# Convolution opening on two queues in another order, and the last attention pair, squares, conversions and layer norms in another order

## The chip, the cores and the metric

The kernel runs on the 8 cores of one Trainium2 chip. Each core computes 2 of the 16 batch elements on its own; there is no exchange between cores. The metric is the device time in microseconds of the slowest core. A core has TensorE (matmuls; PE in the profile), VectorE (DVE), ScalarE (ACT), GpSimd (POOL) and SyncE (SP), each of which works through its own list of instructions in order and waits on semaphores for the others. Matmul results go to eight PSUM banks, everything else lies in SBUF, and DMAs bring data from HBM.

## The reference

For x of shape [16, 64, 2048] the reference computes, in float32:

1. Token stage: a 1-D convolution with 7 taps from 64 to 128 channels, a group norm over the whole element, an exact gelu, a depthwise convolution with 5 taps and stride 2 with bias, a pointwise 128 to 128 product, a second group norm and gelu. The result h is [128, 1024] per element, seen from here on as 128 tokens of 1024 features.
2. Attention: layer norm of h, products with Wq, Wk, Wv (1024 x 1024), rotary embedding, causal softmax over 128 tokens for 16 heads of 64, the product with V and with Wo, added to h.
3. Feed-forward with routed experts: layer norm; z = x A^T (512 values, 64 experts of rank 8); a router takes the 16 best of 64 scores per token and makes a softmax over them; z is multiplied by that gate; out = z B^T times 2, added to h.

## The kernel before

**Precision.** Most products are made from two float16 halves per operand, high and low (hi*hi, hi*lo, lo*hi), so each product is three matmuls. ScalarE makes the high half of a weight by a scaled copy (`high`, L441), and VectorE the low half from the raw piece and the high half (`low`, L1272). The scale of a weight matrix comes from the sum of its squares: ScalarE squares each raw piece with an accumulated sum (`square(piece)`, L463), TensorE adds over partitions (`total(...)`, L926), and VectorE turns that into a power of two (`one_scale`, L1262 to L1268). Weights come in 20 pieces of 128 x 2048 numbers (1 MB): V 0 to 3, K and Q 4 to 11, O 12 to 15, A 16 and 17, B 18 and 19. The convolution uses float32r operands in the same high and low way.

**The opening.** SyncE loads the first element's x in five pieces (`load_x(0, i)`, L371), then the pointwise weights, the parameters, the second element's x, constants and weight pieces. ScalarE's queue loads the taps `cw` in two parts: taps 0 to 2 and taps 3 to 6 (L568). The wait on a transfer is on a semaphore of its own. TensorE first runs 14 matmuls on zeros (`keep_warm`, L931). ScalarE makes the high taps (`weights_high`), the high halves of x in `pair` (`make_pair`) and a copy of them shifted by one column (`shift_pair`); VectorE makes the second copy of the high taps (L1427), then for each piece of x a copy and the low half (`split_x`, L1419 and L1143), and the low taps (`cwl_pair`). TensorE's `convolve_parts` (L730) needs the taps and the split x; `convolve_low` (L740) needs the low taps and the shifted pair. From the fourth block of each element VectorE makes the norm's statistics (`first_norm`, L1151), and TensorE's `average` waits for them.

**The attention's last pair.** The 16 heads go in 8 pairs. For pair j TensorE makes the scores, VectorE the row maxima (`maxima`, L1383), ScalarE the exponentials with their sums (`exps`, L551), VectorE the reciprocal (`invert`, L1393), GpSimd the division (`divide`, L429), TensorE the transpose (`transpose_p`, L884), ScalarE and VectorE the two halves of it (`pt_part`), TensorE the product with V (`weigh_v`, L710), ScalarE and VectorE its halves (`o_part`), and TensorE the product with O. `project_out(f, first, last)` adds the products of pairs first to last-1 into block f: f // 2 is the element and f % 2 the half of 512 features. Block f is complete at last = 8 and only then does VectorE's `residual` (L1408, L1411) read it.

**The feed-forward part.** After both halves of an element's residual VectorE makes mean and variance (`token_moments`), GpSimd the root, VectorE the norm (`layer_norm(t)`, L1240; t = 2 and 3 here), TensorE transposes it (`transpose_xn`, L783), and ScalarE and VectorE make the halves (`xt_part`). TensorE then makes the router's scores (`score_experts`), z (`expand`), transposes the gated z (`transpose_z`, L1078) and multiplies with B (`contract_high`, L1104 and L1105, `contract_low`, L1113, `contract_last`). VectorE takes the best 16 of the scores (`choose`, L1569 to L1577), ScalarE makes the exponentials (`gate_exps`), VectorE gates z (`gate_z`) and adds the result to h (`result`, L1603). `ab_weight` makes the low halves of A and B on VectorE, `a_weight` and `b_weight` the high halves on ScalarE.

All orders are written out by hand: each engine's block in the code is its own list, and the only links between lists are the semaphores.

Of the kernel before, what the change touches and what calls it, by code (L numbers as in the profile page):

```python
# [89 lines left out]
def audio_tower_kernel(nc, x, token_w, pointwise_w, par, w_all, router, const, out):  # L90
# [271 lines left out]
    with whole, attention_only, nc.Block("audio_tower") as block:  # L362

        @block.sync
        def _(sp):
# [19 lines left out]
            for i in range(len(x_in[0])):  # L385
                load_x(0, i)
            sp.dma_start(pw32, pointwise_w).then_inc(pw_in, 16)
# [51 lines left out]
        def _(act):  # L439
# [126 lines left out]
            for i in range(2):  # L566
                c = slice(W_CUT[i], W_CUT[i + 1])
                act.dma_start(cw[:, c], token_w[:, c]).then_inc(conv_w_in[i], 16)  # L568
# [8 lines left out]
            weights_high(0)  # L577
            weights_high(1)
            make_pair(0, 0)
            make_pair(0, 1)  # L580
            shift_pair(0, 0)
            shift_pair(0, 1)
            for i in range(2, len(x_in[0])):
                make_pair(0, i)
                shift_pair(0, i)
# [47 lines left out]
            for j in range(PAIRS):  # L633
# [17 lines left out]
                if j == 6:  # L651
                    o_weight(3)
            o_part(PAIRS - 2)
            pt_part(PAIRS - 1)
            o_part(PAIRS - 1)
            square(17)
            a_weight(0)
            a_weight(1)

# [12 lines left out]
            square(18)  # L672
            square(19)
            gate_exps(0)
            xt_part(B + 1, 0)
            xt_part(B + 1, 1)

# [6 lines left out]
            b_weight(0)  # L684
            zt_part(0)
            b_weight(1)
# [4 lines left out]
        def _(pe):  # L691
# [243 lines left out]
            keep_warm(bank(7), 14)  # L935
# [95 lines left out]
            transpose_p(PAIRS - 1)  # L1031
            project_out(0, 6, 7)
# [3 lines left out]
            total(a_total, A_PIECES, a_totalled, (rotated, 7))  # L1036
            project_out(2, 0, 4)
            project_out(0, 7, 8)
            project_out(1, 7, 8)
            project_out(2, 4, PAIRS)  # L1040
# [52 lines left out]
            def contract_high(b, half):  # L1093
# [3 lines left out]
                if (b, half) == (0, 0):  # L1097

                    pe.wait_ge(b_scaled, 1)
                    pe.wait_ge(bw_high, 2)  # L1100
                dst = ffn_ps[b][half]
                for k in range(ZC):
                    z, c = slice(k * P, (k + 1) * P), k * E + half * BLK
                    pe.matmul(dst, zt_hi[b][:, z], b_hi[:, c:c + BLK], start=k == 0, stop=False)  # L1104
                    pe.matmul(dst, zt_lo[b][:, z], b_hi[:, c:c + BLK], start=False, stop=False)  # L1105

            def contract_low(b, half):

                pe.wait_ge(bw_low, 2)
                dst = ffn_ps[b][half]  # L1110
                for k in range(ZC):
                    z, c = slice(k * P, (k + 1) * P), k * E + half * BLK
                    last = pe.matmul(dst, zt_hi[b][:, z], b_lo[:, c:c + BLK], start=False, stop=k == ZC - 1)  # L1113
# [3 lines left out]
            pe.wait_ge(a_scaled, 1)  # L1117
            transpose_xn(B)
            project_out(3, 0, PAIRS)
# [19 lines left out]
        def _(dve):  # L1139
# [284 lines left out]
            for i in range(2):  # L1424
# [253 lines left out]
```

## Time and profile before

| | us |
|---|---|
| median of 3 runs | 201.5 (200.96 to 202.44) |
| the profiled execution | 200.59 |
| its span, slowest core (core 3) | 198.8 |
| spans of the 8 cores | 197.2 to 198.8 |
| TensorE matmul busy | 183.5 (92%) |
| VectorE busy | 156.4 (79%) |
| ScalarE busy | 131.7 (66%) |
| GpSimd busy | 15.4 (8%) |

The slices of the span, 40 of about 5 us each; a digit is the busy share in tenths, PEclk the granted clock of TensorE in tenths of full speed:

```profile
PE   7779999999999999999999999998985939999894
DVE  1689797689789998989889888898770379888952
ACT  4799295987979968968958976958514078128100
PEclk9999999999999999999999999999998887999999
```

The span runs from a core's first to its last instruction; the time of the execution holds some 2 us more around it. "idle before <-X" in a row is the time for which the engine had nothing to do ahead of that instruction, and what released it.

### The profile page before, as it was taken

The page shows a single profiled execution, that of the slowest core. Times are in us where ns is not written, and L with a number is a line of the kernel's source. Part 1 is how long each engine was busy: PE and PEld are TensorE (multiplying, and loading weights), DVE is VectorE, ACT ScalarE, POOL GpSimd, SP SyncE. Part 2 cuts the span into 40 slices and gives each one's busy share as a digit, 9 for nine tenths or more (in the row PEclk, how much of TensorE's full clock was granted, in tenths as well). Part 3 has the DMA queues.
Part 4 walks back from the last instruction along what each step waited for, and adds up shares of the span by engine and source line. Part 5 has one row for each costly group of instructions (what it writes and reads, how often), then busy time and mean ns, then how long its engine had stood idle before and what let it go on. Part 6 is the DMA issues. An engine that isn't in the chain of part 4 may idle for free.

```text
span 198.8 us, 3280 instructions; the slowest of 8 cores (197.2 to 198.8 us)
## 1 busy us (share of the span) xinstructions
PE 183.5 (92%) x1243; PEld 120.2 (60%) x1243; DVE 156.4 (79%) x327; ACT 131.7 (66%) x193; POOL 15.4 (8%) x30
## 2 busy tenths in 40 slices
PE   7779999999999999999999999998985939999894
PEld 2468887777444467868868778773442425564353
DVE  1689797689789998989889888898770379888952
ACT  4799295987979968968958976958514078128100
POOL 1000101021310000001211201202100010100000
PEclk9999999999999999999999999999998887999999
DMA  4999991000999899555606426000000000000022
GB/s 57 205 328 337 321 315 59 0 2 0 244 265 320 232 284 307 157 127 185 186 30 211 129 86 211 5 0 0 0 3 0 0 0 2 3 0 0 3 106 106
DMA packets 4831, 23.97 MB, mean 121 GB/s; under 512 B 768, under 2 KB 1408, under 8 KB 2256
## 3 DMA queue, kind: packets, MB, share of 16 engines
q1 hardware_dynamic: 4656, 23.54, 39.6%
q10 hardware_dynamic: 160, 0.23, 0.8%
q8 instruction: 10, 0.16, 0.4%
q14 instruction: 5, 0.04, 0.1%
HBM read 22.72 MB, written 1.05 MB: 120 GB/s over the span
## 4 chain that ended last, share of the span: by engine, by line
PE 59%; DVE 25%; ACT 8%; issue 4%; DMA 3%; ACTq 0%; POOL 0%; DVEq 0%
PE banks L704 27%; PE banks L730 6%; DVE kq L1272 4%; ACT prob L551 4%; PE banks L740 4%; PE banks L802 4%; PE banks L818 3%; PE banks L809 3%; DVE vo_lo L1272 3%; DMA xn<-token_w 3%; DVE mx L1383 2%; PE banks L783 2%; DVE qk_lo L1143 2%; DVE qk L1368 2%; PE banks L856 2%
## 5 line engine op out<-in xcount | busy, mean ns | idle before, releaser
L704 PE MATMUL banks<-xt_hi,kq 128*128 128x256 f16 x256 | 45.4, 273 | 0.0
L463 ACT ACTIVATE square_out<-raw 128x2048 bf16<-128x2048 f32 x20 | 38.1, 1907 | 0.4
L704 PE MATMUL banks<-xt_lo,kq 128*128 128x256 f16 x128 | 34.9, 273 | 0.0
L441 ACT ACTIVATE kq<-raw,scl 128x2048 f16<-128x2048 f32 x12 | 23.9, 2002 | 13.1 <-DVEq L1325 10.5
L1272 DVE SCALAR_TENSOR_TENSOR kq<-raw,scl,kq 128x1024 f16<-128x1024 f32 (+1 forms) x20 | 29.7, 1491 | 0.5 <-ACT kq L441 0.2
L704 PEld LDWEIGHTS banks<-xt_hi,kq 128*128 128x128 f16 x256 | 25.2, 98 | 5.7 <-issue 1.7
L551 ACT ACTIVATE prob<-banks,nb,unscale 128x128 f32<-128x128 f32 x32 | 14.2, 453 | 10.8 <-DVE nb L1386 10.8
L1272 DVE SCALAR_TENSOR_TENSOR vo_lo<-raw,scl,vo_hi 128x1024 f16<-128x1024 f32 (+1 forms) x14 | 19.8, 1429 | 0.0
L441 ACT ACTIVATE vo_hi<-raw,scl 128x2048 f16<-128x2048 f32 x8 | 15.8, 2005 | 2.0 <-DVEq L1325 2.0
L730 PE MATMUL banks<-split,cwh_dup 128*128 128x512 f32 (+1 forms) x63 | 14.7, 375 | 2.4 <-DVE split L1143 1.2
L704 PEld LDWEIGHTS banks<-xt_lo,kq 128*128 128x128 f16 x128 | 12.5, 98 | 3.6 <-issue 2.3
L429 POOL TENSOR_TENSOR pn<-prob,rinv 128x512 f32<-128x512 f32 x8 | 8.3, 1039 | 77.6 <-DVE rinv L1393 77.6
L704 PE MATMUL banks<-vo_hi,o_hi 128*128 128x512 f16 x32 | 13.1, 411 | 1.1 <-DVE qk L1368 0.7
L730 PEld LDWEIGHTS banks<-split,cwh_dup 128*128 128x128 f32 x63 | 10.8, 188 | 5.1 <-issue 1.6
L704 PE MATMUL banks<-vo_lo,o_hi 128*128 128x512 f16 x32 | 13.1, 411 | 0.0
L704 PE MATMUL banks<-vo_hi,o_lo 128*128 128x512 f16 x32 | 12.9, 403 | 0.0
L421 POOL TENSOR_TENSOR rstd<-var,half_neg 128x1 f32<-128x1 f32 x8 | 6.3, 784 | 80.1 <-DVE var L1170 44.7
L441 ACT ACTIVATE pair<-xs 64x512 fp32r<-64x512 f32 (+7 forms) x14 | 9.5, 689 | 0.2
L704 PE MATMUL banks<-kq,xt_hi 128*128 128x512 f16 x32 | 9.5, 379 | 0.0
L856 PE MATMUL banks<-e,cst 128*128 128x512 f32 x16 | 8.6, 616 | 0.6 <-DVE e L1361 0.5
L740 PE MATMUL banks<-pair,cwl_pair 128*128 128x512 f32 x32 | 8.6, 396 | 0.0
L1408 DVE SCALAR_TENSOR_TENSOR h_res<-banks,unscale,h_res 128x512 f32<-128x512 f32 x4 | 3.0, 750 | 7.1 <-PE banks L704 6.9
(175 smaller groups left out, 361.8 us busy)
## 6 DMA issues: line engine op xcount, KB each, us to landing
raw<-w_all SPq DMA_DIRECT2D x20, 1024.0 KB, 8.0
out<-raw SPq DMA_DIRECT2D x3, 256.0 KB, 2.3
cst<-const SPq DMA_DIRECT2D x1, 320.0 KB, 6.9
xs<-x SPq DMA_DIRECT2D x1, 259.2 KB, 5.1
xs<-x SPq DMA_DIRECT2D x2, 128.0 KB, 5.2
out<-raw SPq DMA_DIRECT2D x2, 128.0 KB, 1.9
xs<-x SPq DMA_DIRECT2D x1, 252.8 KB, 6.0
xn<-token_w ACTq DMA_DIRECT2D x1, 128.0 KB, 5.0
```

Of the source, the lines that this page charges most:

```text
L421: pool.tensor_tensor(out=rstd[:, i:i + 1], in0=var[:, i:i + 1], in1=half_neg[:, :], op=ALU.pow).then_inc(root_made, 1)
L429: pool.tensor_tensor(out=pn[:, :, :], in0=prob[:, :, :], in1=rinv[:, :].unsqueeze(2).to_broadcast([P, NH, P]), op=ALU.mult).then_inc(divid ...
L441: return act.activation(dst, src, ACT.Copy, **kw)
L463: act.activation(square_out[:, :], raw[piece % RING][:, :], ACT.Square, accum_out=sq[:, sq_col(piece):sq_col(piece) + 1]).then_inc(squared, 1)
L551: act.activation(prob[:, c, :], s_ps[:, hh, b * P:(b + 1) * P], ACT.Exp, bias=nb[:, c:c + 1], scale=u_exp[j // 2], accum_out=rsum[:, c:c + ...
L704: last = pe.matmul(o, l, r, start=first, stop=end)
L730: pe.matmul(dst, cwh_dup[:, k * H:(k + 1) * H], split[b][:, c0 + k:c1 + k], start=(k == 0 and c0 % BLK == 0), stop=False)
L740: last = pe.matmul(conv_ps[b][blk], cwl_pair[:, m * H:(m + 1) * H], pair[b][:, t0 + 2 * m:t0 + 2 * m + BLK], start=False, stop=(m == 3))
L802: pe.matmul(v_ps[b, f], xt_hi[:, k, tokens], vo_hi[:, c:c + BLK], start=k == 0, stop=False)
L809: pe.matmul(v_ps[b, f], xt_lo[:, k, tokens], vo_hi[:, c:c + BLK], start=False, stop=False)
L856: pe.matmul(mix_ps, mix32, e32[:, :], start=True, stop=True).then_inc(mixed, 1)
L1272: return dve.scalar_tensor_tensor(out=dst, in0=src, scalar=scl[:, scale_col:scale_col + 1], in1=hi, op0=ALU.mult, op1=ALU.subtract)
```

## The change

No instruction's work changes, but for five warm-up matmuls that are left out. What changes is orders, and where three waits stand:

- SyncE's queue: first x piece, then taps 3 to 6, then the other x pieces, parameters and so on. ScalarE's queue: taps 0 to 2, then the pointwise weights.
- ScalarE and VectorE in the opening: the first x piece is treated between the two parts of the taps; the third x piece goes ahead of the low taps on VectorE; the shifts of x follow one step later on ScalarE.
- TensorE's warm-up has 9 matmuls in place of 14.
- The eighth pair: on ScalarE `pt_part(6)` and `o_part(5)` go ahead of `exps(7)`, and `square(17)` right behind it; on VectorE `invert(7)` goes behind `pt_part(6)`, `o_part(5)` and a half weight, and the scale of A ahead of the last `o_part` and of the residuals. TensorE's total for A goes ahead of pair 6's products; `project_out(2, ...)` is cut at 2 in place of 4.
- `square(18)` and `square(19)` lie elsewhere; `gate_exps(0)` goes behind the copies of the transposed tokens; `b_weight(1)` goes ahead of `zt_part(0)`; `residual(1, 0)` goes behind `xt_part(B, ...)`; the scale of B goes ahead of `xt_part(B + 1, ...)`; half of B's low part goes ahead of `zt_part(0)` and `choose(1)`.
- TensorE makes `project_out(3, 0, 1)` ahead of the transposes, and waits for B's parts by halves.

```diff
-            for i in range(len(x_in[0])):
+            load_x(0, 0)
+            sp.dma_start(cw[:, W_CUT[1]:], token_w[:, W_CUT[1]:]).then_inc(conv_w_in[1], 16)
+            for i in range(1, len(x_in[0])):
                 load_x(0, i)
-            sp.dma_start(pw32, pointwise_w).then_inc(pw_in, 16)
             sp.dma_start(prm[:, :], par).then_inc(par_in, 16)
...
-            for i in range(2):
-                c = slice(W_CUT[i], W_CUT[i + 1])
-                act.dma_start(cw[:, c], token_w[:, c]).then_inc(conv_w_in[i], 16)
+            act.dma_start(cw[:, 0:W_CUT[1]], token_w[:, 0:W_CUT[1]]).then_inc(conv_w_in[0], 16)
+            act.dma_start(pw32, pointwise_w).then_inc(pw_in, 16)
...
             weights_high(0)
+            make_pair(0, 0)
             weights_high(1)
-            make_pair(0, 0)
             make_pair(0, 1)
+            make_pair(0, 2)
             shift_pair(0, 0)
             shift_pair(0, 1)
-            for i in range(2, len(x_in[0])):
-                make_pair(0, i)
-                shift_pair(0, i)
+            make_pair(0, 3)
+            shift_pair(0, 2)
+            make_pair(0, 4)
+            shift_pair(0, 3)
+            shift_pair(0, 4)
...
-            for j in range(PAIRS):
+            for j in range(PAIRS - 1):
                 exps(j)
...
+            pt_part(PAIRS - 2)
+            o_part(PAIRS - 3)
+            exps(PAIRS - 1)
+            square(17)
             o_part(PAIRS - 2)
             pt_part(PAIRS - 1)
             o_part(PAIRS - 1)
-            square(17)
             a_weight(0)
             a_weight(1)
+            square(18)
...
             xt_part(B, 0)
             xt_part(B, 1)
-            square(18)
             square(19)
-            gate_exps(0)
             xt_part(B + 1, 0)
             xt_part(B + 1, 1)
+            gate_exps(0)
...
             b_weight(0)
+            b_weight(1)
             zt_part(0)
-            b_weight(1)
...
-            keep_warm(bank(7), 14)
+            keep_warm(bank(7), 9)
...
             transpose_p(PAIRS - 1)
+            total(a_total, A_PIECES, a_totalled, (rotated, 7))
             project_out(0, 6, 7)
             project_out(1, 6, 7)
             weigh_v(PAIRS - 1)
 
-            total(a_total, A_PIECES, a_totalled, (rotated, 7))
-            project_out(2, 0, 4)
+            project_out(2, 0, 2)
             project_out(0, 7, 8)
             project_out(1, 7, 8)
-            project_out(2, 4, PAIRS)
+            project_out(2, 2, PAIRS)
...
-                    pe.wait_ge(bw_high, 2)
...
+                    if (b, half) == (0, 0) and k % 2 == 0:
+                        pe.wait_ge(bw_high, k // 2 + 1)
...
-                pe.wait_ge(bw_low, 2)
...
+                    if (b, half) == (0, 0) and k % 2 == 0:
+                        pe.wait_ge(bw_low, k // 2 + 1)
...
             pe.wait_ge(a_scaled, 1)
+            project_out(3, 0, 1)
             transpose_xn(B)
-            project_out(3, 0, PAIRS)
+            project_out(3, 1, PAIRS)
...
+            lower_weights(0)
             split_x(0)
+            lower_weights(1)
             split_x(1)
+            split_x(2)
...
+            maxima(PAIRS - 1)
+            weight_half(10, 1)
+            pt_part(PAIRS - 2)
+            o_part(PAIRS - 3)
+            weight_half(11, 0)
+            invert(PAIRS - 1)
             o_part(PAIRS - 2)
-            weight_half(4 + PAIRS - 1, 1)
+            weight_half(11, 1)
             pt_part(PAIRS - 1)
+            one_scale(A_, a_total, a_totalled, a_scaled, None, None, None)
             o_part(PAIRS - 1)
             residual(0, 0)
-            one_scale(A_, a_total, a_totalled, a_scaled, None, None, None)
             residual(0, 1)
             token_moments(B)
             layer_norm(B)
-            residual(1, 0)
             ab_weight(a_hi, a_lo, A_PIECES, A_, aw_high, aw_low, 0)
             xt_part(B, 0)
             xt_part(B, 1)
+            residual(1, 0)
             ab_weight(a_hi, a_lo, A_PIECES, A_, aw_high, aw_low, 1)
...
             layer_norm(B + 1)
             choose(0)
+            one_scale(B_, b_total, b_totalled, b_scaled, A_, u_ab, SCALING)
             xt_part(B + 1, 0)
             xt_part(B + 1, 1)
-            one_scale(B_, b_total, b_totalled, b_scaled, A_, u_ab, SCALING)
             gate_z(0)
+            ab_weight(b_hi, b_lo, B_PIECES, B_, bw_high, bw_low, 0)
+            zt_part(0)
             choose(1)
-            zt_part(0)
-            ab_weight(b_hi, b_lo, B_PIECES, B_, bw_high, bw_low, 0)
             gate_z(1)
```

## Rows read from the trace of the kernel before

**Rows 1.** Waits from 139 us on: who waited for whom, total, times, longest.
```profile
PE banks L783 <- DVE xn L1240: 3.0, 1, 3.0
PE banks L926 <- ACT square_out L463: 2.4, 1, 2.4
PE banks L1113 <- DVE kq L1272: 0.6, 1, 0.6
```

**Rows 2.** TensorE by stretch: us, busy (count), granted clock, DMA share, GB/s.
```profile
152.60:156.00 3.40, 3.40 (x10) 0.50 0.00 0
163.20:166.20 3.00, 2.97 (x11) 0.50 0.01 3
```

**Rows 3.** Timeline of the last pair: start, us, engine, line, operation, idle before.
```profile
141.10 0.46 ACT L551 ACTIVATE prob<-banks,nb,unscale 128x128 f32<-128x128 f32 x1 [2.77 <-DVE nb L1386]
...
142.85 0.60 ACT L441 ACTIVATE pt_hi<-banks 128x512 f16<-128x512 f32 x1
...
143.26 1.04 POOL L429 TENSOR_TENSOR pn<-prob,rinv 128x512 f32<-128x512 f32 x1 [6.25 <-DVE rinv L1393]
...
146.42 0.60 PE L884 MATMUL banks<-cst,pn 128*128 128x128 f32 x4
...
149.64 1.90 ACT L463 ACTIVATE square_out<-raw 128x2048 bf16<-128x2048 f32 x1
```

**Rows 4.** Timeline of the opening.
```profile
0.73 1.17 ACTq L568 DMA_DIRECT2D xn<-token_w  x2
...
0.89 3.06 SPq L371 DMA_DIRECT2D xs<-x  x5
...
1.18 5.47 PE L931 MATMUL banks<-v_hi 128*128 128x512 f16 x14 [1.18 <-DVE v_hi L1413]
...
6.31 0.42 DVE L1427 CAST cwh_dup<-xn 64x512 fp32r<-64x512 f32 x1 [2.44 <-DMA xn<-token_w]
...
7.75 0.29 DVE L1419 CAST split<-xs 64x256 fp32r<-64x256 f32 x1
...
13.74 1.06 ACT L441 ACTIVATE pair<-xs 64x1040 fp32r<-64x1040 f32 x1
...
20.13 0.70 DVE L1151 BATCH_NORM_STATS2 bn<-banks 128x6 f32<-128x512 f32 x1
```

**Rows 5.** DMA issues of the opening: KB each, median us from issue to landing.
```profile
xs<-x SPq DMA_DIRECT2D x1, 67.2 KB, 3.1
xs<-x SPq DMA_DIRECT2D x1, 64.0 KB, 5.0
```

**Rows 6.** Timeline of VectorE from 157 to 179 us.
```profile
157.05 0.75 DVE L1408 SCALAR_TENSOR_TENSOR h_res<-banks,unscale,h_res 128x512 f32<-128x512 f32 x1 [6.85 <-PE banks L704]
...
159.86 0.75 DVE L1408 SCALAR_TENSOR_TENSOR h_res<-banks,unscale,h_res 128x512 f32<-128x512 f32 x1
...
162.54 1.00 DVE L1240 TENSOR_SCALAR xn<-h_res,ln_mv,rstd 128x512 f32<-128x512 f32 x2 [0.66 <-POOL rstd L421]
...
170.99 0.75 DVE L1408 SCALAR_TENSOR_TENSOR h_res<-banks,unscale,h_res 128x512 f32<-128x512 f32 x1
...
174.59 0.28 DVE L1569 TENSOR_SCALAR sc<-banks,inv 128x64 f32<-128x64 f32 x1
...
178.93 0.23 DVE L1582 SCALAR_TENSOR_TENSOR ex<-left,ex 128x64 f32<-128x64 f32 x1 [0.15 <-DVE unscale L1268]
```

**Rows 7.** Timeline of TensorE: first transposes after xn's wait, first product of score_experts(1).
```profile
163.23 1.94 PE L783 MATMUL banks<-cst,xn 128*128 128x128 f32 x8 [2.98 <-DVE xn L1240]
...
177.68 0.19 PE L704 MATMUL banks<-gr_hi,xt_hi 128*128 128x64 f16 x1
```

**Rows 8.** Costliest groups: count, busy us, mean ns of one, idle before.
```profile
L441 ACT ACTIVATE vo_hi<-raw,scl 128x2048 f16<-128x2048 f32 x8 | 15.8, 2005 | 2.0 <-DVEq L1325 2.0
```

**Rows 9.** Core 1, TensorE by stretch, columns as in the second group.
```profile
158.50:161.90 3.40, 1.45 (x7) 1.00 0.00 0
```

**Rows 10.** Core 1, timeline of TensorE.
```profile
162.93 1.06 PE L783 MATMUL banks<-cst,xn 128*128 128x128 f32 x8 [2.99 <-DVE xn L1240]
```

More of the change, by code:

```diff
@@ L1422, in split_x, with lower_weights @@
                          pair[0][0:CIN, c0:c1].bitcast(F32)).then_inc(x_split, 1)
-            for i in range(2):
+            def lower_weights(i):
                 c = slice(W_CUT[i], W_CUT[i + 1])
@@ L1437, in _ @@
                          taps, highs).then_inc(cw_ready, 1)
-            split_x(2)
             split_x(3)
@@ L1520, in _ @@
             weight_half(3, 0)
-            for j in range(PAIRS):
+            for j in range(PAIRS - 1):
                 maxima(j)
-                if j + 1 < PAIRS:
-                    e_part(j + 1)
+                e_part(j + 1)
                 if j != 5:
@@ L1536, in _ @@
                     o_part(j - 2)
-                if j + 1 < PAIRS:
-                    rotate(j + 1)
-                    qk_part(j + 1)
+                rotate(j + 1)
+                qk_part(j + 1)
                 if j == 4:
```

## Prediction

> **What bounds the kernel now.** I began with the page: TensorE is busy for 92% of the span, VectorE for 79%, ScalarE for 66%, so what can be had is in TensorE's gaps. The slices show them at both ends: the first two and the stretch from slice 31 on, the only place where PEclk drops. The waits of the last 60 us name the gaps [rows 1]: 3.0 us for the normalised tokens xn, 2.4 us for a ScalarE square, 0.6 us for the last low part of B. The first two have a tail: granted clock by stretch [rows 2] shows 3.4 us at 0.50 (1.2 GHz) right behind the square's wait and 3.0 us at 0.50 right behind xn's. Work done at half clock takes twice its time, so they cost some 1.7 and 1.5 us. TensorE thus loses 3.0 + 2.4 + 0.6 + 1.7 + 1.5 = 9.2 us there. The square is square(17): it starts at 149.64 behind the eighth pair's work [rows 3], and total(a_total), which stands in TensorE's order ahead of project_out(2, 0, 4), waits for it. In the opening, VectorE waits until 6.31 for the second part of the taps [rows 4], though the first piece of x is there by then.
>
> **The opening.** Before, the second taps part was issued second on ScalarE's queue and came at 6.31 [rows 4]. The first x piece was issued on SyncE's queue at 0.89 and landed 3.1 us later, at 4.0 [rows 4, 5]. VectorE's splitting of it then took from 6.73 (6.31 + 0.42) to 7.75, 1.0 us [rows 4]. Now it goes ahead of the taps' wait: that is the most that can be won. Against it: the taps (128 KB) now stand second on SyncE's queue, where the 64 KB piece was issued at about 1.5 and took 5.0 us, landing at 6.5 [rows 5]. I take 6.5, 0.2 us late. All later x pieces are issued one DMA later (0.6 us: two issues took 1.17 [rows 4]), and the first of them now lands near 7.2, so VectorE waits another 0.3 us. pointwise_w goes to ScalarE's queue behind the first taps part and replaces 128 KB there by 64 KB; it is wanted only after 12 us, so that costs nothing. The two orders of make_pair and shift_pair hold the same instructions, and split_x(2) ahead of the low taps too. What VectorE still gains, some 0.5 us, is partly lost again: the second image's pieces wait for ScalarE, which converts without a break until its 1040-column piece at 13.74 [rows 4], and I see no reason for that to come sooner. VectorE's fourth statistics at 20.13 [rows 4] come perhaps 0.3 us sooner, and TensorE's average waits for just that. **0.3 us** gained, bounds -1.0 (taps as late as the third DMA on the queue) to +1.0.
>
> keep_warm loses 5 matmuls. 14 took 5.47 us, mostly 0.43 each, until about 6.65 [rows 4]; nine end near 5.05, when the first three taps can begin on the first piece. Their 3 products cover 0.6 us, then TensorE waits until about 7.0. Nobody waits for the warm-up itself, so it costs nothing as long as the clock is granted all the same; if not, see the third rival.
>
> **The last pair.** Until 139 us the order is the same. Now pt_part(6) and o_part(5) go first on ScalarE, since their inputs are made by about 141.0: 0.60 and 0.40 us instead of idling until the exponentials at 141.10. The exponentials then start at 141.5 and end at 143.4 (they took from 141.10 to 142.85) [rows 3]. square(17) follows at once, 1.9 + 0.2 us, until 145.4: TensorE's total is ready before TensorE is. On VectorE pt_part(6), o_part(5) and a half weight now stand ahead of invert(7). So POOL's division goes from 143.26 to about 144.8, ending at 145.8; the transpose of the last pair, which began at 146.42 only because TensorE was late, can start at 145.9 [rows 3]. The other side is ready sooner: weigh_v(6) at 143.8. o_part(6) waits behind the square on ScalarE until 145.4, so the last half of O's low part ends at 147.5, against 147.3, and weigh_v(7) ends at 149.3 as before. Net **0 us**, bounds +0.5 and -1.0, by the 1.0 us of the division and by the slack of TensorE.
>
> **From 149.3 on.** Before, 15 matmuls stood between total(a_total) at 151.68 and the first residual at 157.05 [rows 1, 6]: 5.4 us, less 1.7 for the clock, less 0.4 for the end of the last is 0.22 us a matmul. Now project_out(2, 0, 2) and (0, 7, 8) are 9 matmuls, 2.0 us, so wo_made comes and residual(0, 0) starts at 151.5. On VectorE [rows 6]: one_scale(A) stood between the two residuals, 2.8 us apart, and now stands ahead, under TensorE's work; they follow each other in 1.6. From residual(0, 1) to the norm took 162.54 - 159.86 = 2.7: the norm of token block 2 is at 155.8 instead of 162.54. TensorE's 18 matmuls of project_out(2, 2, 8) and 3 of (3, 0, 1) last until 156.6, so the 3.0 us wait and both slow stretches are gone.
>
> Then VectorE is the bound. It ends the norm at 156.8 and has the same work as between 163.54 and 170.99: 7.45 us, in another order, to 164.25. TensorE has long finished project_out(3) (21 x 0.22 + 1.06 for transposes: 162.3). residual(1, 1) to the last norm 2.7 again [rows 6]: 166.95, its first half 167.5. TensorE by then has done the first scores and 15 matmuls of expand(0), until 166.3: a **new wait of 1.2 us**. It transposes until 168.6 and finishes expand(0) at 170.6.
>
> Here the change moves one_scale(B) ahead of xt_part. VectorE took 178.93 - 174.59 = 4.3 us for choose(0), both xt parts and one_scale, of which 0.3 was waiting [rows 6]. All of it now stands ahead of score_experts(1), where one_scale did not: 167.9 + 4.0 = 171.9 or 172.0. A **second new wait of 1.4 us**. score_experts(1) was at 177.68 [rows 7]; it is now 5.7 us earlier. From there TensorE has the same 21.1 us to the end of the span, less 0.6 us for the last low part of B. For choose(1) now stands behind the first half of B: that half ends by 175.7, the second by 182.5, and contract_low(0, 0), with its waits split in halves, wants the second at 182.8. ScalarE's two B conversions of 2.0 us [rows 8] lie between 171 and 175, before the first transpose of z at 175.3; gate_exps(0) behind the copies is covered by the VectorE chain. End: 172.0 + 21.1 - 0.6 = 192.5, **6.3 us** less than 198.8. The A conversions and square(18), (19) lie in ScalarE's former idle 8 us and are done at 156 and 160.4, before total(b_total) at 162.3; if that cover went, each would cost up to 2.1.
>
> **Sum.** 6.3 + 0.3 = 6.6 us. The profiled execution took 200.6 around its span of 198.8, so 194.0; the median of the runs shown is 0.9 higher, so **194.9 us**. The eight cores' spans lie between 197.2 and 198.8, and the one shown is the slowest; its taps came late, so a core with early taps may win less in the opening and matter less.
>
> **A rule against it.** After the change, TensorE's work between the two new waits is 1.06 us of transposes and 9 matmuls. On core 1 TensorE worked for 1.45 of 3.4 us in one stretch [rows 9], and after the wait there its 8 transposes took 1.06 us [rows 10], where core 3's took 1.94 at half clock [rows 7]: the clock stayed at 1.00. So I keep 2.4 GHz there. The Trainium skill (TensorE: Matmul & The Clock Gate, Part 4: PE-mode transpose) says that transposes do not count as a busy TensorE for the clock in the way matmuls do; by it the clock could fall there although it held on core 1, and the gain would be 1.7 us smaller; the measured row is what I go by.
>
> **Rivals.**
> (1) The clock falls once between the new waits, for 3.4 us: +1.7, 196.6. For it: two waits 3 us apart, each of 1.2 to 1.4; against it: [rows 9, 10]. Chance 0.12.
> (2) The total's wait returns: square(17) and o_part(6) sit in ScalarE's one order; if the exponentials start late, TensorE stands at the total, now ahead of pair 6's products. 2.4 + 1.7 for the clock and 1.7 for a second fall: 200.7, no change. That would be a change that does not do what it says. Against it: 1 us of slack at the total. Chance 0.05.
> (3) The opening loses: the taps land 1 us later behind x, or the shorter warm-up leaves one stretch of 3.4 us at 1.2 GHz. 1.3 to 1.7 us worse: 196.4. Chance 0.13.
> (4) Slower: with 9 warm-up matmuls and a wait of over 1 us behind them the clock is not granted during the convolution at all. Each us at half clock costs 0.5 us, so the 6.6 us are used up once it lasts over 13 us; over the 17 us of dense convolution it costs 8.5: 203.4. Against it: from about 9 us on TensorE waits for nothing for long. Chance 0.04.
> The forecast has 0.66. The range goes from 193.0 (opening at its best, half of the new waits gone) to 197.6 (cases 1 and 3, or both in part); outside are 0.2. The three runs shown spread over 0.7%, and about 1% is what can be told from no change. From the cases (rival 2 is the same, rival 4 slower, a hundredth more for the unforeseen): faster 0.90, same 0.05, slower 0.05.
>
> **What would show it.** TensorE's wait for square_out gone and xn's wait near 1.2; a new wait for xt_lo of 1.4; clock 1.00 from 150 on; first residual near 151.2, last norm near 166.7; taps' cast near 6.5. Wrong, if TensorE's waits after 150 still sum to 5 us, if a slow stretch shows, or if the fourth convolution statistics come later than 20.13.

## The result and the profile after

The changed kernel takes 195.28 us (median of four executions, three of them 193.49 to 195.32) against 201.23 for the kernel before in the same session: ratio 0.9665 [0.9582, 0.9748] (the brackets behind a ratio are its 95% interval). The fourth took 216.9 us with two of its cores at a mean clock of 0.82; nearly every kernel, the one before too, has such executions, or others in which one half of the chip is over 1% longer at a lower clock, the ratios (of means) leave them out, and whether their low clock and the 0.81 described below are one thing is not known. The forecast was 194.9, range 193.0 to 197.6. The profiled execution took 193.49 with a span of 191.7 on its slowest core; the forecast for it was 194.0. Line numbers after are 1 to 16 higher than before.

The page after, its summary and two of its slice rows:

```profile
span 191.7 us, 3271 instructions; the slowest of 8 cores (189.4 to 191.7 us)
...
PE 180.3 (94%) x1238; PEld 119.5 (62%) x1238; DVE 156.0 (81%) x327; ACT 131.3 (69%) x193; POOL 15.4 (8%) x30
...
PE   7599999999999999999999999999898999769994
...
PEclk9879999999999999999999999999999999999999
```

PEclk no longer drops at slices 31 to 34, but now at the second and third slices, in the opening. TensorE's waits from 139 us on (total us, times, longest):

```profile
PE banks L710 <- DVE xt_lo L1152: 1.6, 1, 1.6
PE banks L789 <- DVE xn L1249: 1.2, 1, 1.2
PE banks L710 <- DVE vo_lo L1281: 0.8, 1, 0.8
```

Against [rows 1]: the square's 2.4 and B's 0.6 are gone, xn's 3.0 is 1.2, and xt_lo's 1.6 is new. The 0.8 for vo_lo is a low half of O: TensorE waits for it until 147.1, ahead of the products of pair 6 with O. TensorE by stretch (us, busy, count, granted clock, DMA share, GB/s), the first two being those of [rows 2], the last one the opening:

```profile
152.60:156.00 3.40, 3.40 (x17) 1.00 0.00 0
163.20:166.20 3.00, 2.52 (x12) 1.00 0.00 0
166.20:171.00 4.80, 3.06 (x17) 1.00 0.00 0
171.00:189.00 18.00, 17.32 (x116) 1.00 0.12 45
...
8.50:11.90 3.40, 3.38 (x12) 0.50 0.91 204
```

Both slow stretches are gone; one of 3.4 us at 0.50 stands in the opening. VectorE's timeline after, to be laid beside [rows 4, 6]:

```profile
7.16 0.42 DVE L1436 CAST cwh_dup<-xn 64x512 fp32r<-64x512 f32 x1 [2.21 <-DMA xn<-token_w]
...
20.05 0.70 DVE L1160 BATCH_NORM_STATS2 bn<-banks 128x6 f32<-128x512 f32 x1
...
140.72 0.23 DVE L1395 TENSOR_SCALAR nb<-mx,unscale 128x4 f32<-128x4 f32 x1
...
151.09 0.75 DVE L1417 SCALAR_TENSOR_TENSOR h_res<-banks,unscale,h_res 128x512 f32<-128x512 f32 x1 [1.21 <-PE banks L710]
...
155.40 1.00 DVE L1249 TENSOR_SCALAR xn<-h_res,ln_mv,rstd 128x512 f32<-128x512 f32 x2 [0.66 <-POOL rstd L422]
...
166.34 1.00 DVE L1249 TENSOR_SCALAR xn<-h_res,ln_mv,rstd 128x512 f32<-128x512 f32 x2 [0.66 <-POOL rstd L422]
```

The bias of the eighth pair (nb, 140.72) marks the end of what the change leaves alone. It stood at 140.83 before, so from there to the end of the span it was 58.0 us and is 51.0. That distance is used below, since it does not hold what the opening does. TensorE's two waits of the feed-forward part:

```profile
166.95 1.11 PE L789 MATMUL banks<-cst,xn 128*128 128x128 f32 x8 [1.23 <-DVE xn L1249]
...
171.58 0.20 PE L710 MATMUL banks<-gr_hi,xt_hi 128*128 128x64 f16 x1 [1.58 <-DVE xt_lo L1152]
```

The median lies 1.8 us over the profiled execution. Two others took 195.24 and 195.32; in both, cores 6 and 7 had spans of 193.4 to 193.5 and mean clocks of 0.97 to 0.98, where no other core was over 191.8. This asked for an explanation.

### The profile page after: what moved, and what is told of

It reads as the page before. It is cut to its first block, busy times and chain, and to the rows that moved or that the text cites. A ratio compares the mean times of both kernels' runs of the same rounds, so it can differ in the third digit from the quotient of the medians.

```text
span 191.7 us, 3271 instructions; the slowest of 8 cores (189.4 to 191.7 us)
## 1 busy us (share of the span) xinstructions
PE 180.3 (94%) x1238; PEld 119.5 (62%) x1238; DVE 156.0 (81%) x327; ACT 131.3 (69%) x193; POOL 15.4 (8%) x30
## 4 chain that ended last, share of the span: by engine, by line
PE 58%; DVE 20%; issue 10%; ACT 7%; DMA 3%; POOL 1%; POOLq 0%; DVEq 0%; ACTq 0%; SPq 0%
PE banks L710 23%; PE banks L736 8%; ACT prob L552 4%; PE banks L746 4%; PE banks L808 4%; PE banks L824 4%; PE banks L815 4%; DMA xn<-token_w 3%; DVE kq L1281 2%; DVE vo_lo L1281 2%; DVE mx L1392 2%; DVE qk L1377 2%; PE banks L862 2%; DVE qk_lo L1152 1%; PE banks L716 1%
## 5 line engine op out<-in xcount | busy, mean ns | idle before, releaser
L736 PE MATMUL banks<-split,cwh_dup 128*128 128x512 f32 (+1 forms) x63 | 16.4, 405 | 2.2 <-ACT cwh_dup L442 2.2
L736 PEld LDWEIGHTS banks<-split,cwh_dup 128*128 128x128 f32 x63 | 12.2, 215 | 5.5 <-ACT cwh_dup L442 2.4
L710 PE MATMUL banks<-vo_hi,o_hi 128*128 128x512 f16 x32 | 12.2, 380 | 1.5 <-DVE vo_lo L1281 0.8
L710 PE MATMUL banks<-vo_hi,o_lo 128*128 128x512 f16 x32 | 12.1, 379 | 0.0
L710 PE MATMUL banks<-vo_lo,o_hi 128*128 128x512 f16 x32 | 12.1, 379 | 0.0
L442 ACT ACTIVATE xt_hi<-banks 128x512 f16<-128x512 f32 x8 | 4.3, 594 | 10.8 <-PE banks L789 10.8
```

The source lines that it names most:

```text
L442: return act.activation(dst, src, ACT.Copy, **kw)
L710: last = pe.matmul(o, l, r, start=first, stop=end)
L736: pe.matmul(dst, cwh_dup[:, k * H:(k + 1) * H], split[b][:, c0 + k:c1 + k], start=(k == 0 and c0 % BLK == 0), stop=False)
```

## The experiments

"Low pair" below is two neighbouring cores whose mean granted clock is some 0.02 under the others'. The table has, from one profile of each kernel over its eight cores, the taps' cast (mean and latest), the fourth statistics (mean and latest), and the distance from the bias to the end; where some cores had a clock of 0.81 it stands apart. The column us is the median of all executions. Sessions ran on different chips of the same kind, and medians of different sessions are compared by their ratio to the kernel before, which took 201.16 to 202.0 there. *again*, *warm14*, *opening* and *tail* shared one chip, *total_old*, *pair_old*, *late_scale* and *thin_qk* a second, *wait_fill*, *late14* and *gap_fill* a third; *both_fills* had a fourth.

| kernel | us | ratio | taps' cast (mean, latest) | 4th statistics (mean, latest) | bias to end |
|---|---|---|---|---|---|
| before | 201.2 | 1 | 5.74, 6.31 | 19.56, 20.13 | 57.8 |
| after | 195.28 | 0.967 | 6.09, 7.16 | 18.96, 20.05 | 51.0 |
| again | 195.31 | 0.969 | 5.79, 6.65 | 18.70, 20.58 | 51.0; 53.7 |
| warm14 | 195.43 | 0.970 | 6.11, 7.07 | 18.87, 19.61 | 51.0; 54.0 |
| opening | 201.53 | 1.001 | 5.88, 7.00 | 18.78, 19.97 | 56.2 to 59.6 |
| tail | 195.38 | 0.971 | 5.13, 6.17 | 18.96, 19.99 | 51.0; 54.3 |
| total_old | 201.03 | 0.996 | 6.31, 7.81 | 19.32, 20.73 | 56.7 to 59.3 |
| pair_old | 196.05 | 0.972 | 6.09, 6.67 | 19.39, 22.02 | 51.5; 54.1 |
| late_scale | 194.42 | 0.964 | 6.37, 7.29 | 19.47, 20.86 | 51.4 |
| thin_qk | 195.32 | 0.970 | 6.41, 7.44 | 19.23, 20.10 | 51.0 |
| wait_fill | 194.12 | 0.960 | 6.18, 7.32 | 19.02, 20.09 | 51.0 |
| late14 | 194.14 | 0.959 | 5.96, 7.02 | 18.74, 19.57 | 51.4 |
| gap_fill | 193.50 | 0.958 | 5.97, 6.81 | 18.78, 19.61 | 51.4 |
| both_fills | 193.27 | 0.959 | 5.76, 6.77 | 18.60, 20.95 | 51.0 |

**The changed kernel again**, to see the spread between cores.

> The changed kernel once more, to see by which cores and by how much its executions spread. Three earlier executions took 193.5, 195.2 and 195.3 us, and in the last two cores 6 and 7 had spans of 193.4 us at a mean granted clock of 0.97 to 0.98, where the other cores had 190.4 to 191.8 at 0.99 to 1.00. Theory A (the opening's shorter warm-up loses the clock on some cores): low clocks show up on one or a few cores in most executions, the median is 194.5 to 195.5, and a profile has the slow stretch ahead of 20 us. Theory B (the clock falls between the two new waits at 165 to 172 us): the slow stretch of a profile is there, 1.7 us each. Theory C (no fall; a matter of one chip): all clocks 0.99 or more and a median near 193.5.

195.31; 0.9694 [0.9652, 0.9735]. All six executions had at least one low pair, one of them three, and the longest spans of these pairs were 192.5 to 193.7. TensorE by stretch on core 4, the slowest:

```profile
165.00:174.70 9.70, 7.11 (x59) 1.00 0.00 0
174.80:192.00 17.20, 15.94 (x75) 0.81 0.15 54
```

and on core 0 of the same execution:

```profile
165.00:174.70 9.70, 7.33 (x60) 1.00 0.00 0
174.80:189.00 14.20, 12.94 (x74) 1.00 0.17 66
```

The last 17 us of cores 4 to 7 ran at 0.81, from 174.0 to 174.8 on, some 4 us after TensorE had gone on from the wait for xt_lo. Same instructions, 2.7 us more (53.7 for 51.0). It is neither of the two levels that I had reckoned with.

**The two ends apart.** *opening* is the kernel before with the new queues, orders and warm-up of the opening alone; *tail* is the kernel before with everything else.

```diff
+            load_x(0, 0)
+            sp.dma_start(cw[:, W_CUT[1]:], token_w[:, W_CUT[1]:]).then_inc(conv_w_in[1], 16)
+            for i in range(1, len(x_in[0])):
...
-            keep_warm(bank(7), 14)
+            keep_warm(bank(7), 9)
```

> The kernel before with the opening part of the change alone (both queues, the orders on ScalarE and VectorE up to the split of x, 9 warm-up matmuls). By the prediction 0.3 us faster than before, 200.9 against 201.2. By the trace of the changed kernel, whose fourth convolution statistics came 0.6 us earlier on the mean of the cores and 0.1 us earlier on the slowest, 0.1 to 0.6 us faster; if theory A holds, 1 us slower in some executions and the same or slower in the median.

201.53; 1.0007 [0.9972, 1.0042]. The work between the cast and the fourth statistics did shrink, from 13.8 to 12.9 us on average, and the mean core has its statistics 0.8 us sooner. But the latest taps come at 7.00 against 6.31, and the latest core gains only 0.2.

> The kernel before with all but the opening part of the change. By the prediction's steps 6.3 us faster, 194.9; by the trace of the changed kernel 7.0 us (the time from the last pair's bias to the end went from 58.0 to 51.0 us), 194.2. Theory A: its executions spread little and all clocks are 0.99 or more. Theory B: clocks fall as in the changed kernel.

195.38; 0.9711 [0.9673, 0.9749], with the low pair. All of what can be measured is in the last 60 us, and the opening has no part in the clock of 0.81.

**The warm-up**: the changed kernel with 14 matmuls.

```diff
-            keep_warm(bank(7), 9)
+            keep_warm(bank(7), 14)
```

> The changed kernel with 14 warm-up matmuls as before instead of 9. Theory A (the shorter warm-up loses the clock on some cores in the opening): clocks go back to 0.99 or more on all cores and the median is 1 to 2 us lower than that of the changed kernel, 193.5. Theory B (the clock falls between the late waits): no change, within 0.5 us. A rival of both: the five matmuls stand in the way of the first taps products, which can start at 5.05 us; then it is up to 0.6 us slower on cores with early taps and nothing else.

195.43; 0.9695 [0.9645, 0.9745]. No core fell to half clock in the opening, and the latest statistics are at 19.61 instead of 20.05 to 20.58. The 20.58 is that of core 2 of *again*. The granted clock of that core reads 1.00 throughout, yet the seven products of 512 columns behind its taps' wait took 3.2 us, where core 1 of the changed kernel took 1.9. TensorE ran slower there than its recorded clock says:

```profile
L736 PE MATMUL banks<-split,cwh_dup 128*128 128x512 f32 x7 | 3.2, 628 | 0.0
L736 PE MATMUL banks<-split,cwh_dup 128*128 128x512 f32 x7 | 1.9, 409 | 0.1
```

The median did not move: five of six executions had a low pair, and it sets the time.

**The total of A put back**: square(17) last on ScalarE, total(a_total) and the scale where they were, block 2 cut at 4.

```diff
-            square(17)
             o_part(PAIRS - 2)
             pt_part(PAIRS - 1)
             o_part(PAIRS - 1)
+            square(17)
...
-            total(a_total, A_PIECES, a_totalled, (rotated, 7))
...
-            project_out(2, 0, 2)
+            total(a_total, A_PIECES, a_totalled, (rotated, 7))
+            project_out(2, 0, 4)
...
-            one_scale(A_, a_total, a_totalled, a_scaled, None, None, None)
             residual(0, 1)
+            one_scale(A_, a_total, a_totalled, a_scaled, None, None, None)
```

> The changed kernel with one piece undone: square(17) behind the last o_part of ScalarE, total(a_total) behind weigh_v(7), the cut of project_out(2, ...) at 4 and one_scale(A) between the two residuals. By the prediction's steps this gives back the wait for the square (2.4 us) and the six matmuls and one_scale ahead of the second residual (1.3 + 1.2 us): the last norm, 4 to 6 us later, and, where the clock falls behind the wait, 1.7 more. Expected 198.5 to 200 us. Theory D (the granted clock of 0.81 that pairs of cores show from 174.6 us to their end in most executions of every kernel with the new tail comes from TensorE working without a break from 100 us on): with the break at 149 us back, no core shows 0.81 and the spans of the cores lie within 2.5 us. Theory E (0.81 is a matter of the chip or of the hour): pairs of cores show it here too.

201.03; 0.9963 [0.9924, 1.0002]. Its waits on the slowest core, from 139 us on:

```profile
PE banks L789 <- DVE xn L1249: 3.9, 2, 2.2
PE banks L932 <- ACT square_out L464: 2.4, 1, 2.4
PE banks L710 <- DVE xt_lo L1152: 1.6, 1, 1.6
```

and TensorE by stretch there:

```profile
149.20:152.40 3.20, 0.83 (x9) 1.00 0.00 0
152.60:155.90 3.30, 3.30 (x9) 0.50 0.00 0
...
171.00:199.00 28.00, 22.26 (x142) 1.00 0.10 38
```

The square's wait is back with its stretch at half clock, VectorE's chain starts that much later, and xn's waits grow. With these four moves undone together nothing that can be measured is left of the gain; the other reorderings behind the last pair are worth nothing without them. How the gain splits between the square with its total, the cut and the scale was not tested. The clock is the smaller part: core 7 kept 1.00 up to its end and still needed 56.7 us from the bias, 5.7 more than in the changed kernel; half-clock stretches add 1.1 to 2.6 on the others. The kernel ran 1.0 us slower than the slowest that was expected: xn's waits came to 3.9, and xt_lo's 1.6 stayed beside them.

**The last pair put back**: exps(7) and invert(7) ahead of the parts of pairs 6 and 5.

```diff
+            exps(PAIRS - 1)
             pt_part(PAIRS - 2)
             o_part(PAIRS - 3)
-            exps(PAIRS - 1)
...
+            invert(PAIRS - 1)
             pt_part(PAIRS - 2)
             o_part(PAIRS - 3)
             weight_half(11, 0)
-            invert(PAIRS - 1)
```

> The changed kernel with the last pair's exponentials, reciprocal and division back in the old order (ahead of pt_part(6) and o_part(5)). By the prediction this step is worth 0 us (bounds +0.5 and -1.0): within 0.5 us of the changed kernel, with weigh_v(6) 0.9 us later (near 144.6 in place of 143.7) and the last transpose at about 145.5. Rival: it is what brings the first residual to 151.1; then the first residual comes 0.5 to 1 us later and the time is 0.5 to 1 us more.

196.05; 0.9724 [0.9666, 0.9783]. VectorE on core 2:

```profile
140.02 0.23 DVE L1395 TENSOR_SCALAR nb<-mx,unscale 128x4 f32<-128x4 f32 x1
...
150.87 0.75 DVE L1417 SCALAR_TENSOR_TENSOR h_res<-banks,unscale,h_res 128x512 f32<-128x512 f32 x1 [1.21 <-PE banks L710]
```

From the bias to the first residual it is 10.85 us, against 151.09 - 140.72 = 10.37 in the changed kernel: the new order is worth 0.4 to 0.5 us, also by the distance to the end (51.4 to 51.6 for 51.0). In the same profile core 7 shows the opening at its worst, TensorE by stretch and VectorE's wait for x:

```profile
5.70:9.10 3.40, 1.71 (x12) 1.00 0.88 188
9.10:15.80 6.70, 5.49 (x13) 0.50 1.03 294
16.00:20.00 4.00, 4.00 (x20) 1.00 1.03 352
```

```profile
DVE split L1428 <- DMA xs<-x: 2.8, 2, 1.7
```

Its taps were early (cast at 4.79), yet its fourth statistics came last of all, at 22.02: the second and third pieces of x came late, TensorE was busy for only half of the stretch up to 9.1, and then its clock stood at 0.50 for 6.7 us. From cast to statistics this core took 17.2 us, 4.3 more than the mean of the changed kernel; 5.5 us of matmuls at half clock account for some 2.7 of them, and the waits for x lie beside that.

**The scale of B put back** behind xt_part(3), with b_weight(1) behind zt_part(0) on ScalarE, which takes away most of the second new wait.

```diff
-            choose(0)
-            one_scale(B_, b_total, b_totalled, b_scaled, A_, u_ab, SCALING)
             xt_part(B + 1, 0)
             xt_part(B + 1, 1)
+            choose(0)
+            one_scale(B_, b_total, b_totalled, b_scaled, A_, u_ab, SCALING)
```

> The changed kernel with VectorE's xt parts of the last norm ahead of choose(0) and of the scale of B, and ScalarE's zt_part(0) between the two B conversions. By the prediction's steps TensorE's wait for xt_lo (1.6 us in the changed kernel's trace) goes: score_experts(1) follows expand(0) at 170.0. What comes back: the scale of B is 1.6 us later, the second low part of B as well, which TensorE wants at 181: a wait of 0.5 to 0.9 us there. Net 0.7 to 1.1 us faster than the changed kernel. Rival: VectorE is the bound up to the last part of B, and all of the 1.6 us comes back as a wait: no change.

194.42; 0.9642 [0.9599, 0.9686]. The waits from 139 us on:

```profile
PE banks L789 <- DVE xn L1249: 1.2, 1, 1.2
PE banks L710 <- DVE vo_lo L1281: 0.8, 1, 0.8
PE banks L1084 <- DVE raw L1605: 0.8, 1, 0.8
PE banks L1121 <- DVE kq L1281: 0.7, 1, 0.7
PE banks L1111 <- DVE raw L1152: 0.2, 1, 0.2
```

The 1.6 us came back whole, as 0.8 + 0.7 + 0.2 further on: VectorE is the bound there, and an order of its work moves the wait without shortening it. By its schedule this kernel is 0.4 us worse (51.4), yet its median is 0.9 us lower. Six of its seven executions had no low pair; in the seventh (214.49 us) cores 4 and 5 had mean clocks of 0.964 and 0.963 and spans of 193.2, which may be one. *pair_old*, on the same chip in the same session, had low pairs in all four. So the 0.81 seems to hang on what TensorE does around 170 us.

**Less dense work before it.** In pairs 4 to 7, three of the eight partial products of Q and K are left out.

```diff
+                    if j >= 4:
+                        products(dst, prods[:1], stop=False)
+                        if between:
+                            between()
+                        last = products(dst, prods[4:], start=False)
+                        continue
```

> The changed kernel with 3 of the 8 partial products of Q and K left out for pairs 4 to 7 (72 matmuls of 256 columns less between 105 and 135 us, some 8 us of TensorE's time). VectorE and ScalarE do the same work. The time itself may be up to 4 us less, as TensorE bounds parts of this stretch. Theory D (0.81 comes from TensorE's unbroken work from 100 us on): no core shows 0.81 in the last 18 us. Theory F (it comes from the work of the last 30 us alone, 145 to 175, which is unbroken only since the change): pairs of cores still show it, from 174 us on or shifted with the kernel.

195.32; 0.9695 [0.9639, 0.9752]. Its profile has both waits and no core at 0.81 (51.0 us on all), but half-clock stretches near 108 and 130 us, which the gaps made. So the waits alone do not bring the 0.81; in its other executions mean clocks down to 0.956 can't be told apart from such gaps, and the medians say nothing on it.

**The two waits filled**: the changed kernel with 5 matmuls whose result nobody reads ahead of the last transposes of xn and 7 ahead of score_experts(1).

```diff
-            expand(0, lambda: transpose_xn(B + 1))
+            def warm_and_transpose():
+                keep_warm(bank(0), 5)
+                transpose_xn(B + 1)
+
+            expand(0, warm_and_transpose)
+            keep_warm(bank(0), 7)
```

> The changed kernel with TensorE's two late waits filled by matmuls nobody reads (5 of 512 columns ahead of the last transposes, 7 ahead of score_experts(1), into a free bank): the same order and the same ends, TensorE busy for 2.6 of the 2.8 us that it waited. In the profiles with 0.81, that clock began 9.4 to 10.2 us after the last norm, some 4 us after TensorE went on from its 1.6 us wait. Theory G (0.81 follows TensorE's going on to dense work after these waits): with them filled no pair of cores shows 0.81 and the median is near 193.5. Theory D (it comes from the amount of TensorE's work with no break before it): pairs of cores show it at least as often as in the changed kernel (6 of 6 executions), median 195.3 or more.

194.12; 0.9596 [0.9541, 0.965]. No low pair in any of its executions (one single core at 0.982 in one). TensorE's timeline on the slowest core:

```profile
165.62 1.24 PE L937 MATMUL banks<-v_hi 128*128 128x512 f16 x5
...
169.90 1.67 PE L937 MATMUL banks<-v_hi 128*128 128x512 f16 x7
```

They fit into the waits, so the distance to the end stays at 51.0. TensorE does more, and its clock holds, against the theory that the 0.81 comes from the amount of its work. One rival is left: this chip may be less given to low pairs than the one of *again*, since the changed kernel itself was not run on it. Against that, the kernel before had cores 2 and 3 at 0.953 and 0.961 in one of the executions that were run beside it, the others at 0.974 or more, which looks like a low pair on this chip too.

**The opening filled.** *late14* is *late_scale* with 14 warm-up matmuls; *gap_fill* is *late_scale* with 9, and 5 more between the third and the fourth tap of the first block, where TensorE waits for the taps.

```diff
+                    if b == 0 and c0 == 0 and k * H == W_CUT[1]:
+                        keep_warm(bank(7), 5)
```

> The late_scale kernel with 14 warm-up matmuls in place of 9. In its profile five of eight cores had 3.4 us at half clock between 7 and 12 us, in the kernel with 14 none had. The fourth convolution statistics come 12.5 us after the taps' cast where the clock holds and 12.6 to 13.7 where it falls, so the slowest core should gain 0.3 to 1 us: 193.4 to 194.1 against 194.4, and its executions spread less. Rival: the slowest core is the one with the latest taps in any case, no change.

194.14; 0.959 [0.953, 0.965]. No half clock in the opening of its profile, and no low pair in the five executions that the ratio counts (their median is 193.41).

> The late_scale kernel with its 9 warm-up matmuls, and 5 more between the third and the fourth tap of the first piece, where TensorE waits for the second part of the taps. Same TensorE activity as with 14, but the first three taps are done ahead of it. Should hold the clock as 14 do: no core at half clock between 7 and 12 us, and 0 to 0.3 us better than late14 as the three products (0.6 us) come earlier. Rival: the fill ends at about 7.8 us at 1.2 GHz and delays the fourth tap on cores whose taps land by 6.5: 0.5 us slower on those.

193.50; 0.9582 [0.9534, 0.9629]. The same (median of the six counted: 193.43), and level with 14 at the front: neither is better than the other. Both are 0.5 to 0.6% under *late_scale* (0.9642), with intervals that overlap, so the worth of the fill is likely but not shown by the times; what the profiles show is that the half-clock stretches are gone.

**Both fills on the changed kernel**, the edits of *wait_fill* and *gap_fill* together.

> The changed kernel with both fills: 5 unread matmuls between the third and the fourth tap in the opening (as in gap_fill), 5 and 7 in the two late waits (as in wait_fill). If both readings hold, no core is at half clock between 7 and 12 us and no pair at 0.81 at the end, and the time from the last pair's bias to the end is the changed kernel's 51.0 us, against late_scale's 51.4: median 193.0 to 193.5, 0.3 us under gap_fill (193.5) and 2 us under the changed kernel (195.3). Rival: the absence of 0.81 in three kernels was chance or the hour; then pairs show it again and the median is 195.

193.27 (192.75 to 194.35); 0.9594 [0.9546, 0.9642]. TensorE on core 1, by stretch and in the opening:

```profile
165.00:174.70 9.70, 9.49 (x69) 1.00 0.00 0
174.80:192.00 17.20, 14.99 (x86) 1.00 0.17 62
```

```profile
5.16 0.98 PE L738 MATMUL banks<-split,cwh_dup 128*128 128x256 f32 x3
...
5.93 1.41 PE L939 MATMUL banks<-v_hi 128*128 128x512 f16 x5
...
7.00 1.66 PE L738 MATMUL banks<-split,cwh_dup 128*128 128x256 f32 x11
```

All mean clocks are at 0.998 or above. It beats both kernels: 8.1 us under the one before, 2.0 under the changed one's median, and its slowest execution is under that median too. Its latest fourth statistics, 20.95 on core 1, are not the clock's doing; VectorE's waits there from 8 to 13 us begin with

```profile
DVE split L1435 <- DMA xs<-x: 2.0, 1, 2.0
```

The third piece of x, one DMA further back on its queue than before, came late (VectorE cast it at 9.37). As in core 7 of *pair_old*, it is x and not the taps that was late; this cost of the new queue order was not tested by itself.

## Why the prediction was right, and where it was not

**The total and the clock behind it** were the main step. The square's wait, xn's 3.0 and both stretches at 0.50 went, and *total_old* shows that the moves around the square are the cause: with them undone nothing measurable of the gain is left. Most of it is the earlier chain, 5.7 us on a core whose clock never fell, and not the clock. The rival in which the total's wait returns gave 200.7; the kernel built to have that wait ran in 201.03.

**The last pair** was costed at 0; *pair_old* gives 0.4 to 0.5. This term was mis-sized, within its bounds. The first residual came 10.4 us behind the bias where I had about 10.7.

**From the first residual on** the chain on VectorE held: last norm forecast 166.95, measured 166.34; the new waits 1.2 and 1.4, measured 1.2 and 1.6; score_experts(1) at 172.0, measured 171.58; from there 20.5 to the end, measured 191.7 - 171.58 = 20.1. The tail as a whole was forecast at 6.3 and gave 6.8 to 7.0.

**The opening** was forecast at 0.3 and gave nothing that *opening* can measure. What stands ahead of the taps' wait saved more than I had reckoned, 0.9 us for 0.5; but the taps, forecast 0.2 late, were cast 0.9 later on the slowest core (7.16), and the warm-up that I had costed at nothing left half-clock stretches on one to five of the eight cores in every profile that has 9 matmuls and no fill in the gap. By the prediction's own signs that is one that came out wrong: a slow stretch shows. It is the third rival in small: *warm14* and *gap_fill* take the stretches away, and their latest statistics stand at 19.61, against 20.05 and 20.58 for the changed kernel. The later statistics elsewhere (22.02 in *pair_old*, 20.95 in *both_fills*) are partly or wholly due to late pieces of x, for which I had allowed 0.3 us. The fourth rival did not occur: the clock came back to 1.00 each time, at the latest by 16 us.

**The transposes.** Between the two new waits there are 8 transposes and 9 matmuls, and the clock stayed at 1.00 (163.20:166.20, 166.20:171.00 and from 171 on). The Trainium skill (TensorE: Matmul & The Clock Gate, Part 4: PE-mode transpose) says that transposes do not count as a busy TensorE in the same way, so by it 1.2 GHz was to be feared there. The trace does not bear that out: it went as [rows 9, 10] had it.

**Not foreseen** was the clock of 0.81 on two to six cores in most executions. It costs 2.6 to 3.3 us on a core that has it and, against the kernel in which the waits are filled, 1.2 us by the medians (195.3 and 194.1), if the chips compare. So the median of 195.3 lies close to the forecast of 194.9 partly by luck, because errors met: the tail gave 0.5 to 0.7 more than forecast, the opening 0.3 less, and the clock took back more than 1. Against the profiled execution, which had no core at 0.81, the forecast was 0.5 too high.

**What stays open** is what brings the 0.81. Seen: with the two waits it comes in nearly every execution (*again*, *tail*, *warm14*, *pair_old*), whichever opening stands before; with them filled or the second one removed no execution that a ratio counts has a low pair (*late_scale*, *wait_fill*, *late14*, *gap_fill*, *both_fills*). Only *late_scale* was run beside a kernel with the waits on one chip, so that the waits have a part in it is likely and not shown. Not settled either: *total_old* and *thin_qk* keep waits of 1.2 to 2.4 us there and have no core at 0.81 in their profiles, so the waits alone are not enough; that full speed over a long time before them is needed is my guess, no more than argued.

## What to carry to other kernels

A wait of the bounding engine costs its own length, and can cost the clock behind it: of the waits of 2.4 and 3.0 us on eight cores of the kernel before, 11 of 16 had a stretch at half clock behind them; of the later waits of 1.2 and 1.6 us none had. Find the one operation on another engine that is waited for, and see whether it can start ahead of work that is not urgent; here the moves around one square and its total decided the whole measured gain. Where such a wait can't be removed because another engine is the bound, matmuls that nobody reads can be fitted into it: in *wait_fill* they cost nothing (51.0 us as before), and the clock held. A load moved to another queue comes when that queue lets it, and so do the loads behind it: look at all cores, since the latest sets the time, and at several executions, since one profile (here 193.49) may lack what most of them have.

## What the hardware showed that I had not expected

- **A third granted clock, 0.81**, on neighbouring cores in pairs, from 174 to 176 us to the end, some time behind two waits of 1.2 and 1.6 us. The Trainium skill (TensorE: Matmul & The Clock Gate, Seeing it yourself) tells of a limiter that takes a whole die to 13/16 within 5 to 20 us of a third core starting dense matmuls. The level agrees (0.81); the rest does not: in the profiled executions all eight cores ran matmuls up to 174 us without it, and in most executions it was pairs, not a die.
- **More work, and no low clock**: with 12 unread matmuls a core in the waits none of six executions had a low pair, on another chip than the one where six of six had one.
- **The recorded clock can miss a slow stretch**: on core 2 of *again* it reads 1.00 while seven products of 512 columns take 3.2 us, against 1.9 on a core at full speed.
- **The same transfer, second on a queue at the start of the kernel, spreads widely**: over cores and kernels the taps' cast came between 4.55 and 7.81 us with the taps on SyncE's queue, and between 4.45 and 6.31 with them on ScalarE's (*before*, *tail*).
